# The router's normalisation on ScalarE instead of VectorE, and an out-projection part ahead of the first transposes

### Which function is being tuned?

```python
def _layernorm(x, axis=-1, eps=1e-05):
    m = jnp.mean(x, axis=axis, keepdims=True)
    v = jnp.var(x, axis=axis, keepdims=True)
    return (x - m) / jnp.sqrt(v + eps)

def _L0_ffn_ref(hidden_states, router_weight, router_bias, expert_bias):
    ...
    logits = jnp.einsum('th,eh->te', flat, router_weight) + router_bias
    scores = jax.nn.softmax(logits, axis=-1)
    topk_w, topk_idx = jax.lax.top_k(scores, K_TOP)
    w_sum = topk_w.sum(axis=-1, keepdims=True)
    w_dense = jnp.zeros((T, E), dtype=scores.dtype).at[jnp.arange(T)[:, None], topk_idx].add(topk_w)
    bias_mix = jnp.einsum('te,eh->th', w_dense, expert_bias)
    out = flat * w_sum + bias_mix
    return out.reshape(B, S, H)
...
    x = x + _L0_xattn_ref(_layernorm(x, axis=-1), ctx_1024, ctx_1024, 0, mask_SxS2_ff0)
    x = x + _L0_attn_ref(_layernorm(x, axis=-1), ...)
    x = x + _L0_ffn_ref(_layernorm(x, axis=-1), L0_ffn_router_weight, L0_ffn_router_bias, L0_ffn_expert_bias)
```

### Which lines change?

The normalisation of a router tile moves from VectorE's tensor_scalar (subtract the mean, multiply by the inverse deviation) to ScalarE's activation with a scale and a bias, of tile n + 2 at the end of turn n. GpSimd computes the bias, minus the mean times the inverse deviation, in two more small operations behind its power, with a zero tile that it sets before. In the prologue ScalarE normalises tile 0 ahead of its table load and tile 1 after the copies of tile 0. On TensorE the norm sums and the first part of the last out-projection come before the first tile's transposes.

```diff
-        d_rp = signal("d_rp", 1)
+        d_rp = signal("d_rp", 3)
...
-        def d_dve_norm(dve, n, par, late=True):
-            dve.wait_ge(d_rp.sem, d_rp.at(n, 1))
-            if late:
-                dve.wait_ge(d_sc.sem, d_sc.at(n - 2, 4))
+        def d_act_norm(act, n, par, first=False):
+            act.wait_ge(d_rp.sem, d_rp.at(n, 3))
+            if not first:
+                act.wait_ge(d_sc.sem, d_sc.at(n - 2, 4))
+            act.sem_inc(stand, 1)
             for q in range(4):
-                dve.tensor_scalar(d_xh[:, par, q, :], acc[:, d_slot(n) * 4 + q, :], d_mv[:, q, 0:1], d_rstd[:, q:q + 1],
-                                  ALU.subtract, ALU.mult).then_inc(d_xn.sem, 1)
+                act.activation(d_xh[:, par, q, :], acc[:, d_slot(n) * 4 + q, :], ACT.Identity, scale=d_rstd[:, q:q + 1],
+                               bias=d_shift[:, 1, q:q + 1]).then_inc(d_xn.sem, 1)
...
         def d_pool(pool, n):
             pool.wait_ge(d_stat.sem, d_stat.at(n, 9))
             pool.tensor_tensor(d_rstd, d_vpe, half_neg[:, :], ALU.pow).then_inc(d_rp.sem, 1)
+            pool.wait_ge(d_rp.sem, d_rp.at(n, 1))
+            pool.sem_inc(stand, 1)
+            pool.tensor_tensor(d_shift[:, 0], d_mv[:, :, 0], d_rstd, ALU.mult).then_inc(d_rp.sem, 1)
+            pool.wait_ge(d_rp.sem, d_rp.at(n, 2))
+            pool.sem_inc(stand, 1)
+            pool.tensor_tensor(d_shift[:, 1], d_zero, d_shift[:, 0], ALU.subtract).then_inc(d_rp.sem, 1)
...
+            pool.wait_ge(c_proj.sem, c_proj.at(G * TILES - 1, CT + GATES))
+            pool.memset(d_zero, 0.0).then_inc(d_z.sem, 1)
+            pool.wait_ge(d_z.sem, 1)
             d_pool(pool, 0)
...
             y_high(act, G * TILES, 1)
+            d_act_norm(act, 0, 0, first=True)
             act.preload_act_table_set("exp_and_others")
             d_act_x(act, 0, first=True)
+            d_act_norm(act, 1, 1, first=True)
             d_act_raw(act, 0, first=True)
...
                 d_act_scaled(act, n, par, first)
+                if not late:
+                    d_act_norm(act, n + 2, par)
...
-            d_dve_norm(dve, 0, 0, late=False)
             y_low(dve, G * TILES, 0, 1)
...
                 d_dve_logits(dve, n)
-                if not last:
-                    d_dve_norm(dve, n + 1, 1 - par, late=not first)
                 d_dve_choose(dve, n)
...
             total_square(pe, G * TILES)
+            norm_sums(pe, G * TILES)
+            out_product(pe, G * TILES, 0)
             d_pe_x(pe, 0, 0, first=True)
-            out_product(pe, G * TILES, 0)
             out_product(pe, G * TILES, 1)
-            norm_sums(pe, G * TILES)
             pe.wait_ge(d_w.sem, 64)
             d_pe_raw(pe, 0)
```

More of the change, by code:

```diff
@@ L1195, in build @@
         d_rstd = view(4)
+        d_shift = view(2, 4)
+        d_zero = view(4)
+        d_z = signal("d_z", 1)
         d_w = signal("d_w", 64)
         d_stat = signal("d_stat", 9)
-        d_rp = signal("d_rp", 1)
+        d_rp = signal("d_rp", 3)
         d_xn = signal("d_xn", 4)
```

### Where does the old version spend its time?

One profiled execution on the slowest core, in us unless ns is written; L12 is line 12 of the kernel. 1 busy time (PEld: TensorE's weight loads), 2 busy tenths in 40 slices (PEclk: granted clock), 3 DMA queues, 4 the chain that ended last, 5 costly groups with the idle time before them and its releaser, 6 DMA issues. The chain is left out here.

```text
span 3697.7 us, 77996 instructions
## 1 busy us (share of the span) xinstructions
PE 3280.5 (89%) x28026; PEld 1798.1 (49%) x28026; DVE 2905.7 (79%) x4296; ACT 1826.9 (49%) x2491; POOL 717.1 (19%) x435
## 2 busy tenths in 40 slices
PE   5666666339999999999999999999999999999965
PEld 4444454224555555555555555555555555555533
DVE  8999997657777777777777777777777777777778
ACT  5777777444444444444444444444444444444433
POOL 3444454331111111111111111111111111111123
PEclk9888888669999999999999999999999999999987
DMA  2222222442112221211221132122212112211102
GB/s 80 83 88 87 95 88 71 181 166 70 45 45 76 66 57 45 85 46 56 85 57 45 45 85 68 45 50 80 55 58 75 57 45 54 82 63 45 34 12 80
DMA packets 86179, 254.28 MB, mean 69 GB/s; under 512 B 11520, under 2 KB 20352, under 8 KB 72832
## 3 DMA queue, kind: packets, MB, share of 16 engines
q1 hardware_dynamic: 84992, 245.45, 21.9%
q0 software_dynamic: 1152, 8.39, 0.6%
HBM read 206.63 MB, written 47.19 MB: 69 GB/s over the span
## 5 line engine op out<-in xcount | busy, mean ns | idle before, releaser
L801 PE MATMUL bank<-work 128*128 128x512 f16 x7680 | 1713.3, 379 | 0.0
L801 PEld LDWEIGHTS bank<-work 128*128 128x128 f16 x7680 | 736.4, 98 | 860.7 <-issue 2.4
L1040 DVE SCALAR_TENSOR_TENSOR work<-bank,cw,work 128x488 f32<-128x488 f32 (+2 forms) x1152 | 842.4, 731 | 282.3 <-ACT work L926 211.9
L841 PE MATMUL bank<-work 128*128 128x512 f16 x3120 | 707.0, 380 | 2.6 <-DVE acc L1023 2.6
L926 ACT ACTIVATE work<-bank,cb,cw 128x512 f32<-128x512 f32 x384 | 297.4, 775 | 746.2 <-PE bank L801 742.1
L931 ACT ACTIVATE work<-work 128x512 f32<-128x512 f32 x384 | 242.0, 630 | 732.2 <-DVE work L1040 732.2
L1099 POOL TENSOR_TENSOR work<-work 128x1024 f32<-128x1024 f32 x65 | 153.2, 2357 | 2047.4 <-ACT work L908 2047.4
L841 PEld LDWEIGHTS bank<-work 128*128 128x128 f16 x3120 | 305.7, 98 | 329.1 <-issue 5.9
L1023 DVE SCALAR_TENSOR_TENSOR acc<-bank,work,acc 128x512 f32 x260 | 194.0, 747 | 215.3 <-PE bank L841 215.1
L1053 DVE TENSOR_TENSOR_SCAN work<-work,eye 128x512 f32<-128x512 f32 x256 | 304.1, 1209 | 0.0
L391 PE MATMUL bank<-ident,work 128*128 128x128 f32 x1024 | 178.7, 332 | 134.5 <-ACT work L373 105.6
(11 more groups left out here) (148 smaller groups left out, 3518.2 us busy)
## 6 DMA issues: line engine op xcount, KB each, us to landing
work<-xt SPq DMA_DIRECT2D x64, 1024.0 KB, 4.8
work<-da SPq DMA_DIRECT2D x128, 512.0 KB, 6.9
work<-in_w_in SPq DMA_DIRECT2D x16, 768.0 KB, 4.3
w_split<-work SPq DMA_DIRECT2D x16, 768.0 KB, 3.3
work<-w_split SPq DMA_DIRECT2D x24, 512.0 KB, 3.6
acc<-in_x SPq DMA_DIRECT2D x32, 256.0 KB, 3.9
work<-in_w_in SPq DMA_DIRECT2D x16, 512.0 KB, 3.6
w_split<-work SPq DMA_DIRECT2D x16, 512.0 KB, 2.7
```

The lines of the kernel that those rows point to most:

```text
L801: mm = pe.matmul(b[:, :], w_g[:, n, w_part, k, :], xT[:, par, x_part, k, :], start=s == 0, stop=s == len(steps) - 1)
L841: mm = pe.matmul(bank[6 + q % 2][:, :], yn[:, y_part, t, q * P:(q + 1) * P], w_o[:, w_part, t, :], start=s == 0, stop=s == len(steps) - 1)
L1040: dve.scalar_tensor_tensor(out=o[:, :, s:], in0=h[:, :, 0:SEQ - s], scalar=cw[:, bass.ds(i, 1), tap], in1=o[:, :, s:], op0=ALU.mult, op1=A ...
```

### How fast was the old version?

| | |
|---|---|
| median of three runs | 3705.02 us (3698.08 to 3713.47) |
| the profiled execution's own time | 3699.33 us |
| its span | 3697.7 us |
| TensorE, matmuls busy | 89% of the span |
| VectorE busy | 79% |
| ScalarE busy | 49% |
| GpSimd busy | 19% |
| router stage: VectorE's last adds of the state-space layer's heads to the end | 3537 to 3698 us |

### Did it help?

Change in run time: -0.44%.

The changed kernel takes 3688.53 us (median of 6 runs, 3686.1 to 3693.41) against 3703.32 us before (6 runs, 3698.08 to 3713.47): ratio 0.9956, with a 95% interval of 0.994 to 0.9973. That is 16 us less by the ratio, with an interval of 10 to 22 us.

The account below looks back on a forecast made before the run. VectorE was taken to pace the router stage, about 160 us of a 3705 us kernel. Savings of 10.5, 6, about half and 1.5 to 2 us sum to 19 us: 3686 us, 8 times in 10 between 3674 and 3698 us.

Parts of the forecast that it names:

- The pace before: Router stage: VectorE sets the pace, its largest piece in a 15.4 us middle turn being the 5.89 us normalisation.
- The new loop: Router's middle turns: exponential, choice, expert add and statistics, GpSimd's power and small operations, four ScalarE passes, 13.3 us in all.
- the middle turns: Five router turns between exponentials: 2.1 us less in each, from 15.4 us to 13.3 us, 10.5 us in all.
- the turn of tile 6: Router turn with no norm left: falls to about 10 us by the TensorE and ScalarE path, 6 us less.
- The first turn: Router's first turn, ahead of the middle ones: gives about half a microsecond.
- The entry: Ahead of the first turn: earlier norm sums give 1.5 to 2 us, as four out-projection parts still queue on TensorE.
- The way to the other side: Router turns: small GpSimd operations cost 1.01 us each, adds block VectorE 2.4 us; turn some 17.5 us, kernel 3709 us.

### Why was the prediction right?

The main cause of the gain is the move of the norm from VectorE to ScalarE, because on VectorE it ran into GpSimd's adds of the scaled rows. The changed kernel took 3688.53 us against 3703.32 us. With the move alone, at TensorE's old order, the kernel took 3690.56 us, ratio 0.9962 to the kernel before; with the new order alone 3700.42 us, ratio 0.9988. With the adds cut to 16 columns, the kernel before shortened its middle turns (a turn is the time from one tile's exponential to the next; five of the seven are middle ones) from 15.1 to 11.9 us and VectorE's norm from 5.9 to 2.0 us; the same cut left the changed kernel's middle turns at 13.86 us.

The trace shows which VectorE operations suffer beside the adds. The norm, and subtractions with both inputs in SBUF, were held up (a subtraction of 256 columns took 2.1 to 2.42 us instead of 0.42 us); the reduction, and, at the kernel's end, the expert adds with one input in PSUM, kept their times, 0.42 and 0.64 us. The Trainium skill, page "SBUF — State Buffer", section "SBUF: two separate sides", calls the port pair of VectorE and GpSimd "an exclusive lock, not a bandwidth split", taken for a whole instruction by whichever starts first, a GpSimd operation or a VectorE operation in a two-port mode or with two SBUF inputs. The trace agrees: in the changed kernel's turn of tile 6 the first of two adds ends at 3674.81 us and the held subtraction, begun at 3672.99 us, at 3675.09 us.

**The pace before** was VectorE's, as the prediction said: it was busy for 73.7 of 75.5 us in the five middle turns.

**The new loop** that the prediction put in place of VectorE's pace was named rightly: exponential, choice, adds and statistics, GpSimd, ScalarE's norm, next exponential. In the changed kernel's turn from 3650.30 to 3664.14 us each link starts within half a microsecond of the end of the one before, VectorE waits for each exponential (19.7 us in five turns), and with ScalarE's norm cut to 16 columns the turn fell from 13.86 to 12.64 us.

**The term that was mis-sized is the middle turns**: 10.5 us was forecast for five of them, 6.2 us was measured. Two steps were off. The gain was taken from one turn of 15.4 us, while the five turns are 15.1 us on the mean, and the exponentials stand 13.4 to 17.7 us apart. They are 13.4 and 13.6 us apart where VectorE's norm takes 3.93 us, 15.4 and 15.5 us where it takes 5.8 to 5.9 us, and 17.7 us where, besides a norm of 5.89 us, the subtraction ahead of the next exponential is held up and takes 2.42 us. The last of these in the timeline of the kernel before, with the shorter norm that follows it:

```profile
3617.89 2.42 DVE L1250 TENSOR_TENSOR work<-work 128x256 f32<-128x256 f32 x1
3620.23 3.93 DVE L1240 TENSOR_SCALAR work<-acc,work 128x512 f32 x4
```

And the new turn was put at 13.3 us and is 13.86 us: from the power's start to ScalarE's first pass it takes 2.23 us in the turn shown, with each small operation at 0.20 us but a wait of 0.18 us or more ahead of each, where 1.71 us was counted, 0.35 us for each small operation without a row to show it.

**The other terms**: the turn of tile 6 was forecast to give 6 us and gave 5.8 us, falling from 16.8 to 11.0 us and not to 10 us. 1.7 us of that turn is a subtraction held up by the adds: it takes 2.10 us, and with the adds cut 0.42 us, where the turn took 9.35 us. The first turn gave 1.3 us where half a microsecond was counted: before, the subtraction at its end was held up by the adds and took 2.25 us, after it 0.42 us. The entry, up to the first exponential, gave 2.5 us where 1.5 to 2 us was counted; the new order alone gave 2.4 us there. The reason given, that out-projection parts still queue on TensorE, holds: the mean square came 7.6 us sooner, and VectorE then waited for four such parts. The sum was 19 us, and 15.6 us is what the router's part, from the last head outputs to the end, lost.

That 3686 us came within 2.5 us of 3688.53 us is partly luck: the middle turns were counted 4.3 us too high, the first turn and the entry together 1.3 to 1.8 us too low, and the time from which the 19 us were taken, 3705.02 us, is 1.7 us above the later median of 3703.32 us. The result is 0.44% faster, so within 0.5%, which the prediction gave a chance of 0.49.

This is the turn of tile 6 in the timeline of the changed kernel:

```profile
3672.45 4.84 POOL L1285 TENSOR_TENSOR acc<-acc,work 128x1024 f32<-128x1024 f32 x2 [6.67 <-ACT work L1279]
...
3672.99 2.10 DVE L1254 TENSOR_TENSOR work<-work 128x256 f32<-128x256 f32 x1
3675.12 0.42 ACT L1352 ACTIVATE work<-work 128x256 f32<-128x256 f32 x1 [1.53 <-DVE work L1254]
```

**The way to the other side** did not come about. The small GpSimd operations were feared at the power's 1.01 us each and took 0.20 us, the first of them 0.33 and 0.47 us in two of the five middle turns. The adds were feared beside the logits and the choice; in the middle turns they hold up neither, because GpSimd starts them behind its three small operations, when the subtraction of the maximum is over, and ends them before the choice's own subtraction begins. VectorE was held up by them only where ScalarE's norm is missing (tile 6) or cut short. The 3709 us given for this way are also about 2 us more than its own terms: five turns of 17.5 us instead of 15.4 us are 10.5 us more, the other terms give back some 8 us, and that makes about 3707 us.

### What carries over to other kernels?

An operation that looks dear in a row may be waiting for a neighbour's engine: compare the same instruction with and without that neighbour (here 5.9 and 2.0 us) before its price is used. Moving such work to an idle engine removes the collision, but if the receiving engine must run it ahead of the next step's first operation, a new loop can form: 26.7 us of VectorE's busy time were freed in the middle turns, and these became 6.2 us shorter. Ask also whether the neighbour could be moved instead: with the adds cut to 16 columns the router's part took 135.6 us with the norm on VectorE and 140.0 us with the norm on ScalarE. No run moved the whole adds elsewhere, so what that would give is not shown. Take the gain of a repeated turn from the mean of all its turns and not from one.

### What was not expected of the hardware?

GpSimd pays for the collision too: the operation behind its power, 0.20 us in three of the five middle turns, took 0.47 us in the turn where it started together with VectorE's subtraction of 0.42 us (both at 3618.95 us), and 0.33 us in the turn where it started 0.15 us after it.

```profile
3618.95 0.42 DVE L1254 TENSOR_TENSOR work<-work 128x256 f32<-128x256 f32 x1
3618.95 0.47 POOL L1371 TENSOR_TENSOR work<-work 128x4 f32<-128x4 f32 x1 [0.19 <-POOL work L1368]
```

At the entry the changed kernel has such a collision of its own: the two passes that form the low part of the last gated rows take 5.31 us beside GpSimd's sums of squares, while with TensorE's new order alone, where VectorE's norm still stood ahead of them and they ran after those sums, they took 2.47 us. The entry got shorter all the same.

A ScalarE pass with a scale and a bias from memory has a mean of 801 ns in the middle turns, one of the same 512 columns with the scale alone 715 ns. The Trainium skill, page "ScalarE: Activation LUTs", section "What ACT_TABLE_LOAD costs", gives about 93 ns for each such operand; the trace agrees, with 86 ns.
